# Four products for the sums of a norm, one transposition of the maxima for two images, and the residual on one engine

### Which function is being tuned?

```python
xn = ln2d(x, norm1_g, norm1_b)                 # over the 64 channels, eps 1e-6
w = window_partition(roll(xn, (-4, -4)), 8)    # windows of 64 tokens
a = mha(w, in_w, in_b, out_w, out_b) @ proj_w.T + proj_b
y = x + roll(window_reverse(a), (4, 4))
z = ln2d(y, norm2_g, norm2_b)
z = gelu(einsum('bchw,oc->bohw', z, fc1_w) + fc1_b)
return y + einsum('bchw,oc->bohw', z, fc2_w) + fc2_b

def ln2d(x, g, b):
    mu = mean(x, axis=1)
    var = mean((x - mu) ** 2, axis=1)
    return (x - mu) * rsqrt(var + 1e-6) * g + b
```

### What does the change do?

Three things are changed. The sums of the second norm come from four products with the ones as the stationary side (32 columns) and y beside its squares as the moving side, 128 columns each; VectorE then transposes the 128 x 128 result and takes the square of the mean itself, which ScalarE did for six tiles. From tile 1 on, the low part and the transposition of the maxima are done once a tile for both images, behind the second image's maxima, so both of GpSimd's spreads now come behind it, with the norm's power and widening between them. The residual of tiles 3 and 4, which ScalarE and GpSimd shared, goes to VectorE. In the last three slots TensorE weighs the values and projects out ahead of the first shift instead of behind it. The squares get a buffer of full length, and `ln2_scale` reads its factors in the new order.

```diff
         spread8 = early[:, E_SPREAD:E_SPREAD + 8]
         spread16 = early[:, E_SPREAD + 8:E_SPREAD + 24]
-        ones2 = early[:, E_ONES:E_ONES + 2]
+        ones2 = early[:, E_ONES:E_ONES + 32]
         slot_mask = early[:, E_SLOT:E_SLOT + SLOTS]
...
         attn_tok = sb("attn_tok", [P, 16, 16])
         attn = sb("attn", [P, TOK])
-        y_all = sb("y_all", [P, ALL])
-        y_sq = sb("y_sq", [P, TOK])
-        y_part = sb("y_part", [P, TOK])
-        y_mean = sb("y_mean", [P, BLK, 2])
+        y_both = sb("y_both", [P, 2, ALL])
+        y_all = y_both[:, 0, :]
+        y_sq = y_both[:, 1, :]
+        y_stat = sb("y_stat", [P, 2, BLK, 32])
         y_msq = sb("y_msq", [P, BLK, 2])
...
                     pe.wait_ge(w_fc1_made, 1)
                 if k >= 1:
-                    pe.wait_ge(y_var_done, k)
+                    pe.wait_ge(y_stat_done, k)
                 for j in range(4):
...
                 pe.wait_ge(y_done, k + 1)
                 pe.wait_ge(y_squared, k + 1)
-                for n in range(BLK):
-                    for s in range(2):
-                        for j in range(4):
-                            c = n * P + 32 * j
-                            src = y_sq[:, c:c + 32] if s else y_all[:, k * TOK + c:k * TOK + c + 32]
-                            ins = nc.tensor.matmul(ps_o[32 * j:32 * j + 32, 0, 4 * n + 2 * s:4 * n + 2 * s + 2], src, ones2,
-                                                   start=True, stop=True, tile_position=(0, 32 * j))
+                for j in range(4):
+                    c = k * TOK + L * j
+                    ins = nc.tensor.matmul(ps_o[32 * j:32 * j + 32, 0, 0:2 * L], ones2, y_both[:, :, c:c + L],
+                                           start=True, stop=True, tile_position=(0, 32 * j))
                 ins.then_inc(y_summed, 1)
...
                 if t >= TILES - 2:
                     y_spread(t - AHEAD - 1)
+                if t >= TILES - 3:
+                    weigh_values(t - 1, 1)
+                    project_out(t - 2)
                 shift_scores(t, 0)
...
                 if tile_ok(t + AHEAD):
                     project_qkv(t + AHEAD)
-                if t >= 2:
+                if 2 <= t < TILES - 3:
                     weigh_values(t - 1, 1)
...
             def find_max(k, w):
                 dve.wait_ge(scores_done, 2 * k + w + 1)
-                if k >= 1:
-                    dve.wait_ge(max_transposed, 2 * k + w - 1)
+                if k == 1:
+                    dve.wait_ge(max_transposed, w + 1)
+                elif k >= 2:
+                    dve.wait_ge(max_transposed, k + 1)
                 nc.vector.tensor_reduce(row_max[:, w, 0:16],
                                         score_bank(k, w)[:].rearrange("q g (h j) -> q (g h) j", j=L),
                                         axis=AX.X, op=ALU.max).then_inc(max_found, 1)
-            def split_max(k, w):
-                dve.wait_ge(max_found, 2 * k + w + 1)
+            def split_max_first(w):
+                dve.wait_ge(max_found, w + 1)
                 nc.vector.tensor_tensor(row_max[:, w, 16:32], row_max[:, w, 0:16], bf16_high(row_max[:, w, 0:16]),
                                         op=ALU.subtract).then_inc(max_split, 1)
-            def transpose_max(k, w):
-                dve.wait_ge(max_split, 2 * k + w + 1)
-                if k >= 1:
-                    dve.wait_ge(max_spread, 2 * k + w - 1)
+            def transpose_max_first(w):
+                dve.wait_ge(max_split, w + 1)
                 nc.vector.transpose(max_t[:, w, :], row_max[:, w, :]).then_inc(max_transposed, 1)
+            def split_max(k):
+                dve.wait_ge(max_found, 2 * k + 2)
+                nc.vector.tensor_tensor(row_max[:, :, 16:32], row_max[:, :, 0:16],
+                                        row_max[:].bitcast(BF16).rearrange("q w (i b) -> q w i b", b=2)[:, :, 0:16, 1],
+                                        op=ALU.subtract).then_inc(max_split, 1)
+            def transpose_max(k):
+                dve.wait_ge(max_split, k + 2)
+                dve.wait_ge(max_spread, 2 * k)
+                nc.vector.transpose(max_t[:].rearrange("q w i -> q (w i)"), row_max[:].rearrange("q w i -> q (w i)")).then_inc(max_transposed, 1)
             def transpose_sums(k):
...
                                                op0=ALU.add, op1=ALU.add).then_inc(y_done, 1)
             def ln2_var(k):
-                o = ps_o[:, 0, 0:8].rearrange("q (n s w) -> q n s w", n=BLK, s=2)
                 dve.wait_ge(y_summed, k + 1)
-                if k >= TILES - 2:
+                if k >= 1:
                     dve.wait_ge(y_var_done, k)
-                    nc.vector.tensor_copy(y_mean[:], o[:, :, 0, :]).then_inc(y_mean_done, 1)
-                    dve.wait_ge(y_mean_done, k - TILES + 3)
-                    nc.vector.tensor_tensor(y_msq[:], y_mean[:], y_mean[:], op=ALU.mult).then_inc(y_msq_done, 1)
+                nc.vector.transpose(y_stat[:].rearrange("q s b r -> q (s b r)"), ps_o[:, 0, 0:2 * L]).then_inc(y_stat_done, 1)
+                dve.wait_ge(y_stat_done, k + 1)
+                nc.vector.tensor_tensor(y_msq[:], y_stat[:, 0, :, 0:2], y_stat[:, 0, :, 0:2], op=ALU.mult).then_inc(y_msq_done, 1)
                 dve.wait_ge(y_msq_done, k + 1)
                 if k >= 1:
                     dve.wait_ge(y_rstd_done, k)
-                nc.vector.scalar_tensor_tensor(y_var[:], o[:, :, 1, :], EPS, y_msq[:],
+                nc.vector.scalar_tensor_tensor(y_var[:], y_stat[:, 1, :, 0:2], EPS, y_msq[:],
                                                op0=ALU.add, op1=ALU.subtract).then_inc(y_var_done, 1)
             def ln2_scale(k):
                 dve.wait_ge(y_rstd_spread, k + 2 if k in (TILES - 4, TILES - 2) else k + 1)
-                nc.vector.tensor_tensor(z_all[:, tokens(k)], y_all[:, tokens(k)], spread_bank(k)[:, 0:TOK],
+                nc.vector.tensor_tensor(z_all[:, tokens(k)].rearrange("q (j b i) -> q j b i", j=4, b=BLK),
+                                        y_all[:, tokens(k)].rearrange("q (j b i) -> q j b i", j=4, b=BLK),
+                                        spread_bank(k)[:, 0:TOK].rearrange("q (b j i) -> q j b i", j=4, b=BLK),
                                         op=ALU.mult).then_inc(z_done, 1)
...
                 if tile_ok(t - 1):
                     transpose_sums(t - 1)
-                if tile_ok(t + 1):
-                    split_max(t + 1, 0)
-                if tile_ok(t - 2) and t - 2 not in SPLIT:
+                if tile_ok(t - 2):
                     residual(t - 2)
-                if tile_ok(t + 1):
-                    transpose_max(t + 1, 0)
                 if tile_ok(t - 1):
...
                 if tile_ok(t + 1):
                     find_max(t + 1, 1)
+                    split_max(t + 1)
+                    transpose_max(t + 1)
                 if tile_ok(t - 1):
                     scale_attn(t - 1)
-                if tile_ok(t + 1):
-                    split_max(t + 1, 1)
                 if t == 0:
                     late_weights()
-                if tile_ok(t + 1):
-                    transpose_max(t + 1, 1)
                 if t == 0:
...
                     act.wait_ge(values_weighed, 2 * (k - 1) + w + 1)
                 nc.scalar.activation(probs[:, w, :], scores_t_bank(k, w)[:].rearrange("q g c -> q (g c)"), ACT.Exp).then_inc(probs_done, 1)
-            def bias_y(k):
-                act.wait_ge(out_projected, k + 1)
-                if k > SPLIT[0]:
-                    act.wait_ge(y_done, k)
-                nc.scalar.activation(y_part[:], ps_o[:, 0, 0:TOK], ACT.Identity, bias=b_out[:, 0:1]).then_inc(y_part_done, 1)
             def square_y(k):
                 act.wait_ge(y_done, k + 1)
-                if k >= 1:
-                    act.wait_ge(y_summed, k)
-                nc.scalar.activation(y_sq[:], y_all[:, tokens(k)], ACT.Square).then_inc(y_squared, 1)
+                nc.scalar.activation(y_sq[:, tokens(k)], y_all[:, tokens(k)], ACT.Square).then_inc(y_squared, 1)
             def mask_k_first():
...
                     ins = nc.scalar.activation(masked[C:P, 0, h, w], qk[0:C, 0, w], ACT.Copy, scale=slot_mask[0:C, h:h + 1])
                 ins.then_inc(q_masked_act, 1)
-            def square_mean(k):
-                act.wait_ge(y_summed, k + 1)
-                if k >= 1:
-                    act.wait_ge(y_var_done, k)
-                nc.scalar.activation(y_msq[:], ps_o[:, 0, 0:8].rearrange("q (n s w) -> q n s w", n=BLK, s=2)[:, :, 0, :],
-                                     ACT.Square).then_inc(y_msq_done, 1)
             def gelu(s, m):
...
                     copy_qk(t + AHEAD)
                     copy_v(t + AHEAD)
-                if t - 2 in SPLIT:
-                    bias_y(t - 2)
                 if tile_ok(t - 2):
...
                 if tile_ok(t + AHEAD + 1):
                     copy_xn(t + AHEAD + 1)
-                if tile_ok(t - 2):
-                    square_mean(t - 2)
```

(29 more changed lines are left out.)

### What does the profiler show before the change?

The page is one execution under the profiler, slowest core; times in us unless marked ns, Lnnn a source line. Parts: engine busy times, 40 slices in busy tenths (PEclk is TensorE's granted clock), DMA queues, the critical chain, the costliest instruction groups (busy, mean ns, idle before and its releaser), DMA issues.

```text
span 86.6 us, 4248 instructions
## 1 busy us (share of the span) xinstructions
PE 79.7 (92%) x1770; PEld 47.0 (54%) x1770; DVE 64.4 (74%) x208; ACT 51.0 (59%) x85; POOL 53.3 (62%) x64
## 2 busy tenths in 40 slices
PE   5997999896999999899999998989999999999950
PEld 5984747453856664664756556436563533323420
DVE  4999989989999979889978799878661952333160
ACT  0395898973567566588296266445489466544400
POOL 7988819993793861999684596994908045700000
PEclk9999999999999999999999999999999999999999
DMA  1899510111110111111111111000000000032142
GB/s 20 223 346 410 221 42 0 49 51 47 46 51 32 53 48 46 45 60 32 58 41 61 46 38 46 23 0 8 0 8 8 0 0 0 0 121 79 50 158 88
DMA packets 3619, 5.74 MB, mean 66 GB/s; under 512 B 1072, under 2 KB 1840, under 8 KB 3472
## 3 DMA queue, kind: packets, MB, share of 16 engines
q1 hardware_dynamic: 2736, 3.08, 10.5%
q10 hardware_dynamic: 864, 2.39, 7.6%
HBM read 2.65 MB, written 1.05 MB: 43 GB/s over the span
## 4 chain that ended last, share of the span: by engine, by line
PE 73%; DVE 17%; issue 5%; ACT 1%; ACTq 0%
PE ps_s L320 15%; PE ps_u L411 9%; PE ps_u L484 5%; PE ps_o L425 4%; PE ps_s L468 4%; PE ps_t L320 4%; PE ps_t L394 4%; DVE stats L624 3%; PE ps_t L468 3%; PE ps_m L294 3%; PE ps_o L437 3%; DVE row_max L644 3%; PE ps_m L468 2%; PE ps_m L283 2%; PE ps_o L484 2%
## 5 line engine op out<-in xcount | busy, mean ns | idle before, releaser
L1045 POOL TENSOR_TENSOR max_x<-max_t,early 128x512 bf16<-128x512 bf16 x14 | 14.7, 1049 | 10.5 <-DVE max_t L657 10.5
L644 DVE TENSOR_REDUCE row_max<-ps_s 128x16 f32<-128x1024 f32 x15 | 18.2, 1214 | 2.9 <-PE ps_s L320 2.7
L914 ACT ACTIVATE probs<-ps_t 128x1024 f32<-128x1024 f32 x13 | 13.3, 1024 | 9.8 <-PE ps_t L394 9.4
L320 PE MATMUL ps_s<-masked,qk 32*64 32x256 f32 x240 | 16.9, 388 | 1.3 <-DVE row_max L644 0.7
L320 PE MATMUL ps_t<-masked,qk 32*64 32x256 f32 x224 | 15.5, 387 | 0.0
L1054 POOL TENSOR_TENSOR rstd<-y_var,minus_half 128x4 f32<-128x4 f32 x8 | 8.3, 1034 | 6.3 <-DVE y_var L703 6.3
L320 PEld LDWEIGHTS ps_s<-masked,qk 32*64 32x64 f32 x240 | 8.1, 131 | 5.9 <-issue 2.4
L411 PE MATMUL ps_u<-probs,vz 128*32 128x64 f32 x512 | 10.5, 222 | 0.0
L411 PEld LDWEIGHTS ps_u<-probs,vz 128*32 128x32 f32 x512 | 8.0, 109 | 3.4 <-issue 3.0
L1030 POOL TENSOR_TENSOR rstd<-var,minus_half 128x4 f32<-128x4 f32 x8 | 8.5, 1061 | 1.0 <-DVE var L632 0.4
L663 DVE STREAM_TRANSPOSE sums<-ps_u 128x512 f32<-128x512 f32 x8 | 5.7, 706 | 3.4 <-PE ps_u L411 3.4
(11 more groups left out here) (115 smaller groups left out, 152.0 us busy)
## 6 DMA issues: line engine op xcount, KB each, us to landing
masked<-qk SPq DMA_DIRECT2D x54, 32.0 KB, 2.1
x_ch<-x_ch_d ACTq DMA_DIRECT2D x1, 1024.0 KB, 8.6
out_d<-result SPq DMA_DIRECT2D x3, 256.0 KB, 2.5
x_tok<-x_tok_d ACTq DMA_DIRECT2D x1, 512.0 KB, 6.5
late<-late_d ACTq DMA_DIRECT2D x1, 352.0 KB, 5.2
x_tok<-x_tok_d SPq DMA_DIRECT2D x2, 128.0 KB, 3.2
x_tok<-x_tok_d ACTq DMA_DIRECT2D x1, 256.0 KB, 4.2
out_d<-result SPq DMA_DIRECT2D x2, 128.0 KB, 2.3
```

The source lines that it names most:

```text
L320: return nc.tensor.matmul(ps[o:o + L, g, n * TOK:(n + 1) * TOK], qk[r:r + RG, b, w, t], masked[r:r + RG, b, :, w, t], start=(n == 0), stop ...
L644: nc.vector.tensor_reduce(row_max[:, w, 0:16], score_bank(k, w)[:].rearrange("q g (h j) -> q (g h) j", j=L), axis=AX.X, op=ALU.max).then_i ...
L914: nc.scalar.activation(probs[:, w, :], scores_t_bank(k, w)[:].rearrange("q g c -> q (g c)"), ACT.Exp).then_inc(probs_done, 1)
L1045: nc.gpsimd.tensor_tensor(max_x[:, k % 2, w, :].rearrange("q (n i) -> q n i", n=16), bf16_high(max_t[:, w, :]).unsqueeze(1).to_broadcast([ ...
```

### How long did it take before?

| what | value |
| --- | --- |
| time, median of 2 runs | 90.47 us (90.06 to 90.88) |
| profiled execution: its own time | 88.36 us |
| profiled execution: span of the trace | 86.6 us |
| PE busy | 79.7 us, 92% |
| DVE busy | 64.4 us, 74% |
| ACT busy | 51.0 us, 59% |
| POOL busy | 53.3 us, 62% |
| chain that ended last | PE 73%, DVE 17%, issue 5%, ACT 1% |
| granted TensorE clock | 1.00 in all slices |
| residual on VectorE (x6) / on GpSimd (x2) | 0.458 / 0.727 us each |
| split (x16) / transposition of the maxima (x16) | 0.156 / 0.209 us each |
| slots 3 to 6 by the chain of waits | 6.21, 6.21, 5.50, 5.67 us |

### What was predicted before the run?

The prediction took TensorE to bound the slots of one tile each. Early slots -0.3, slots 5 to 7 +0.9, the tail's two sums -0.4 and small things gave about +0.1 us, hence 90.4 us, range 89.0 to 91.8.

### Faster or slower?

Change in run time: +2.3%.

The changed kernel is slower: the ratio to the kernel before is 1.023, with a 95% interval of 1.019 to 1.028, which leaves open whether it is slower by more than 2%. The medians are 92.14 us (11 executions, 90.34 to 92.51) against 88.59 us (10 executions, 87.84 to 90.88). The median of 92.14 holds executions with a mean granted clock of 0.98 and a span 1.9 us longer; the ratio leaves them out and sets 90.34 us against 88.3 (90.34 divided by it).

The account below looks back on a forecast made before the run.

Parts of the forecast that it names:

- The forecast of 90.4 us, within 2%: Whole kernel: about +0.1 us, no change, range 89.0 to 91.8 us; chance 0.74 of staying within 2%.
- the early slots: First slots: TensorE's saving from the new sums, partly eaten by the first shift's late spread, summed to -0.3 us.
- the rest behind them: Tail, behind slots 5 to 7: the two sums of the second norm there were to save 0.4 us.
- TensorE bounds the slots: Slots of one tile each: TensorE is the bound, busy 5.23 of 5.50 us in the fifth slot, VectorE 4.97.
- The sums save 0.2 us a tile on TensorE, 0.4 us in the tail: Second norm's sums: 0.43 us becomes 0.21 a tile, 1.7 us over eight tiles; the tail's two sums -0.4 us.
- The first image's shift meets its spread 0.2 us late in the first slots: First slots: both spreads wait for one transposition, so the first shift comes about 0.2 us late, eating the saving.
- Slots 5 to 7 lose 0.9 us by the second spread: Slots 5 to 7: second spread behind power and widening on GpSimd, 0.2 to 0.4 us lost each, 0.9 in all.
- VectorE's queue: VectorE's slots: loses a 0.16 us split and a transposition, gains a transposition, a square and two 0.46 us residuals, lengthening slots.
- The side to slower: Slots 3 to 7: VectorE and GpSimd both end last, 0.5 us more each, giving 92.9 us; slower by over 2%, chance 0.12.

### Why was the prediction wrong?

**The main cause.** The kernel became slower because one transposition for both images put the second image's spread at the end of a chain on GpSimd: first spread 1.14 us, wait for VectorE's variance 0.3, power 1.04, widening 0.86, second spread 1.05. TensorE's shift of the second image waited for it 0.48, 0.29 and 1.06 us in slots 5, 6 and 7, 1.83 us of the 3.0 us that TensorE stood idle more in slots 3 to 7. The rest is mostly 0.35 us for the first image's spread in slot 3 and 0.23 and 0.69 us for VectorE in slots 4 and 5. TensorE was busy 1.0 us less, so the five slots grew by 2.0 us. With the maxima and TensorE's order in the last three slots as before, and the rest of the change kept, the ratio fell from 1.023 to 1.006. With GpSimd's order alone turned (both spreads first), and the norm's statistics in PSUM in both kernels, it fell from 1.033 to 1.012, by 1.6 us in slots 3 to 7. Both spreads first without that change to the statistics made it 1.038, for then VectorE's variance was held behind GpSimd, 0.97 us in place of 0.16 in each slot. With the statistics in PSUM and both spreads first, what TensorE still waited for in these slots was VectorE's longer queue (0.38 to 0.45 us, three times), the first spread (0.3, twice) and once, 0.37 us, a variance that only that kernel waits for. The new sums make the same chain longer, by a transposition of 0.27 us and a square ahead of the variance; with them undone alone the ratio was 1.010. By the middle values the effects overlap and don't add up. TensorE's new order in the last three slots was undone only together with the maxima, so its own part stays open.

**The forecast of 90.4 us, within 2%.** It was no change on a kernel at 90.47 us, the median of two executions; ten have 88.59, so the base was 1.9 us high. That 90.4 lies beside the 90.34 us of the changed kernel's executions at a clock of 1.00 is luck: the base was too high by what the change was too small. The median of 92.14 lies over the range, which ended at 91.8. What counts is the difference: +0.1 us forecast, +1.9 in the spans (88.5 against 86.6 us), ratio 1.023. By the forecast's own terms: the early slots +0.3 us in place of -0.3, slots 5 to 7 +1.65 in place of +0.9, and the rest behind them -0.1 in place of -0.4.

**TensorE bounds the slots: right before, wrong after.** It was busy for 5.16 of 5.43 us in slot 5 before, and 4.74 of 5.91 after.

**The sums save 0.2 us a tile on TensorE, 0.4 us in the tail: missed.** They saved between -0.01 and 0.11 us a slot, by the start of the next scores, and nothing in the tail. The step halved the output projection's 0.43 us and set the 0.21 against 0.43 us for the old sums. The half was right where the sums follow other products (0.22 us in the chain), but there the old ones held only 0.28 us; their 0.43 was read in slot 5, behind an idle gap of 0.27 us. In the tail, where nothing overlaps them, both forms hold 0.43 us of the chain. So the step set a figure for overlapped products against one for products that stand alone.

**The first image's shift meets its spread 0.2 us late in the first slots: right in kind.** It was 0.35 us in slot 3. Slots 3 and 4 grew by 0.25 and 0.14 us, where the sum had -0.3 us for the early slots. The slots ahead of slot 3 gained only 0.06 us.

**Slots 5 to 7 lose 0.9 us by the second spread: the mechanism was right, the size was off.** This is the largest term and the one that failed most. The forecast had the second spread end near 52.8 us; it ended at 53.13, in a slot that began 0.33 us later, so the chain on GpSimd was right within 0.1 us. But 52.8 is 0.84 us behind the 51.96 at which the shift had begun, and the forecast took only 0.2 to 0.4 us of it, for all three slots alike and without saying what would hide the rest. Counted from its slot's start, the second shift came 0.96, 0.22 and 1.06 us later in slots 5, 6 and 7, and the slots grew by 0.48, 0.17 and 1.00 us, 1.65 together. In slot 5 half of it was given back, 0.27 us of that by the old kernel's idle gap ahead of the sums, which went; in slot 6 the old shift was late already (4.48 us into the slot, behind a gap of 0.24 us); in slot 7 almost nothing hid it. There the old GpSimd had done the second spread ahead of the power and the widening, and now that spread closes a chain of 4.4 us.

**VectorE's queue was counted as load and not as order.** The text said that two residuals of 0.46 us and a transposition lengthen slots it nearly fills, but gave it no term of its own. In slot 5 the next scores waited 0.69 us for row_max, since the attention's scaling and transposition, the transposition of the sums, the square, the variance and the scaling of z all stood ahead of that reduction. Putting two residuals back onto ScalarE and GpSimd made it worse (1.064, in part by a lower clock), for on GpSimd they stood ahead of the second spread, in slot 6 with a wait of 1.99 us for ScalarE's part, and TensorE then waited 1.49 and 2.25 us. Whether the residuals on VectorE would cost something with the spreads elsewhere was not tried.

**The side to slower was named, and held for unlikely.** The forecast's way to slower was that VectorE and GpSimd both end last in slots 3 to 7, at 0.5 us a slot, and it gave slower by over 2% a chance of 0.12. TensorE did wait for one or the other in each of these slots, and they grew by 0.14 to 1.00 us, 0.4 in the mean.

### What carries over to other kernels?

When two small operations are merged into one, ask what the earlier half had released: here 0.3 us less a tile on VectorE cost a start that two spreads on another engine hung on. Then walk that engine's queue in its order, slot by slot, since what stood behind the early piece now stands ahead of the late one. Reordering the queue needs the same look at what runs beside it: with both spreads first, the wait went, and a stall of 0.81 us a tile on VectorE came in its place.

### What did the runs show of the hardware?

- A VectorE operation with both tensor inputs in SBUF is held while GpSimd's spread, which reads SBUF, runs: the variance of 128x4 took 0.97 us in place of 0.16 and ended within 0.02 us of the spreads, five times out of five; the square took 0.59 us in place of 0.16 in the kernel with the maxima as before, and a split of the maxima 0.94 us in place of 0.19 (61.02 us, beside a spread of 60.88 to 61.93) with the residual shared. With one of the two inputs in PSUM the variance took 0.16 us under the same spreads, and the kernel went from a ratio of 1.038 to 1.012. The Trainium skill has this in "SBUF — State Buffer", section "Who interferes with whom"; the trace agrees.
- In the chain, four products of 128 columns in four column groups held TensorE for 0.22 us behind other products, and 0.42 to 0.43 us when they stood alone; four of 256 columns held it for 0.43 us behind other products, and 0.57 us in the tail (72.33 us).
- In the kernel with the residual of two tiles back on ScalarE and GpSimd, TensorE waited 2.25 us for one spread, ran on at a granted clock of 1.00 for 1.14 us, and then had a mean granted clock of 0.74 over 6.47 us, a mean of both levels: it was 0.50, which is 1.2 GHz, from 64.5 to 66.0 us, and 1.00, 2.4 GHz, from 67.5 us on. Sixteen score products took 1.72 us there and 1.09 us at a clock of 1.00.
